# Scores of a 16-head attention: keys projected transposed, key norms moved into the exponential, fp32 matmuls on row halves, and a new order of the stages

### Which function is being tuned?

```python
kv = x @ Wkv                          # x is already layer-normed; k, v: 64 columns each
k, v = kv[..., :64], kv[..., 64:]
q = _layer_norm(x, gamma) @ Wq        # (b, 256, 16*64)
k = concatenate([null_k, k]); v = concatenate([null_v, v])   # 2 null keys: 258 keys
q = _l2norm(q) * q_scale
k = _l2norm(k) * k_scale
sim = einsum('bhid,bjd->bhij', q, k) * 8.0
sim = where(causal_mask, -max, sim)   # causal, the first 64 rows see the first 64 columns
out = einsum('bhij,bjd->bhid', softmax(sim), v)
return out.transpose(0, 2, 1, 3).reshape(b, n, 1024) @ Wout
```

### What does the change do?

- Keys are projected directly in transposed form, twice, into rows 0 to 63 and 64 to 127 of one bank, the null keys added by a matmul with the identity. They are not normalised: the key norms (squares summed by a matmul with ones) enter as the `scale` of the exponential. Values are projected from features that are already scaled by the layer norm.
- The high and low parts are gone. Queries are copied once from PSUM after transposition, and a score job is plain fp32 over 64 rows, head 0 of a pair on rows 0 to 63 and head 1 on rows 64 to 127, into two banks.
- The first quad is projected, normalised and transposed in two pairs of 2 heads. The sums that ScalarE accumulated in 8 pieces are gone.
- The order on every engine is new: quads 2 and 3 are projected between the score jobs, the last late job comes after the ends, and `Wout` is applied to tile 0 first for quads 0 to 2. The 14 matmuls on zeros ahead of the first scores and the 4 ahead of the query transposition are gone; 1 and 2 are put elsewhere.
- The third load of `wq` waits for the first.

```diff
-JOBS = [("wide", 0), ("wide", 1), ("late", 0), ("wide", 2), ("wide", 3), ("late", 1),
-        ("wide", 4), ("wide", 5), ("late", 2), ("wide", 6), ("wide", 7), ("late", 3), ("ends",)]
-JOB_BANKS = [1, 0, 4, 1, 0, 2, 3, 1, 0, 2, 3, 1, 0]
+JOBS = [("pair", 0), ("pair", 1), ("late", 0), ("even", 1), ("odd", 1), ("late", 1), ("even", 2), ("odd", 2), ("late", 2),
+        ("even", 3), ("odd", 3), ("ends", 0), ("late", 3)]
+JOB_SIMS = [1, 2, 3, 4, 4, 5, 6, 6, 7, 8, 8, 9, 10]
 RING = 4
-SUMMED_BY_ACT = 1
 LONG_FIRST = (1, 0)
-SPINS_START, SPINS_COPY, SPINS_QUERIES, SPINS_X, SPINS_HOP, SPINS_NORM, SPINS_EXP = 17, 6, 4, 3, 3, 3, 5
-SPINS_SIMS, SPINS_LATE, SPINS_MEANS, SPINS_GATES, SPINS_DOWN = 14, 14, 4, 3, 4
+SPINS_START, SPINS_ROWS, SPINS_COPY, SPINS_PAIR, SPINS_X, SPINS_HOP, SPINS_NORM, SPINS_EXP = 17, 1, 0, 2, 3, 3, 3, 5
+SPINS_LATE, SPINS_MEANS, SPINS_GATES, SPINS_DOWN = 14, 4, 3, 4
...
-        ring = [bank(f"ring{i}") for i in range(RING)]
-        two = bank("two", (P, 2, 512))
-        tr, yb = bank("tr"), bank("yb")
+        banks = bank("banks", (P, 8, 512))
+        ring = [banks[:, i] for i in range(RING)]
+        two, tr, yb = banks[:, 4:6], banks[:, 6], banks[:, 7]
+        score_banks = [banks[:, 0:2], banks[:, 2:4]]
...
+        pair_banks, pairT_banks = [ring[1][:, 0:SEQ], ring[2][:, 0:SEQ]], [ring[3], tr]
+        q_banks = [None, two[:, 1], yb, yb]
...
+            pool.wait_ge(s_first_ve, 1)
+            nc.gpsimd.tensor_tensor(rstd[:], ve[:], neghalf[:, 0:TILES], ALU.pow).then_inc(s_first_rstd, 1)
...
+            def pair_norms(c):
+                pool.wait_ge(s_pair_ss, c + 1)
+                nc.gpsimd.tensor_tensor(pair_rn[:, c].rearrange("p t h -> p (t h)"), pair_ss[:, c, 1].rearrange("p t h -> p (t h)"),
+                                        neghalf[:, 0:2 * TILES], ALU.pow).then_inc(s_pair_rn, 1)
...
-            query_norms(0)
+            pair_norms(0)
+            pair_norms(1)
             key_norms()
             query_norms(1)
-            key_rstds()
+            for j in range(3):
+                mask(j)
             query_norms(2)
             pool.wait_ge(s_ld_wq[2], 16)
             pool.dma_start(half[:], half_in).then_inc(s_ld_half, 16)
-            for j in range(3):
-                mask(j)
+            mask(3)
+            mask(4)
             query_norms(3)
-            for j in range(3, len(JOBS)):
+            mask(5)
+            for j in range(6, len(JOBS)):
                 mask(j)
...
+            def pair_sums(c):
+                dve.wait_ge(s_pair_sq, c + 1)
+                nc.vector.tensor_reduce(pair_ss[:, c, 0].rearrange("p t h -> p (t h)"),
+                                        pair_sq[:, c].rearrange("p (h d) -> p h d", d=DH), AX.X, ALU.add).then_inc(s_pair_ss_raw, 1)
+                dve.wait_ge(s_pair_ss_raw, c + 1)
+                dve.wait_ge(s_floor, 1)
+                tt(pair_ss[:, c, 1], pair_ss[:, c, 0], floor[:].unsqueeze(2).to_broadcast([P, TILES, 2]), ALU.max).then_inc(s_pair_ss, 1)
+
+            def pair_scaled(c):
+                dve.wait_ge(s_pair_rn, c + 1)
+                got = pair_banks[c].rearrange("p (h d) -> p h d", d=DH)
+                r = pair_rn[:, c].rearrange("p t h -> p (t h)").unsqueeze(2).to_broadcast([P, TILES * 2, DH])
+                tt(pair_qn[:, c].rearrange("p t (h d) -> p (t h) d", h=2), got, r, ALU.mult).then_inc(s_pair_qn, 1)
...
-            def query_rests(g):
-                src = (tr, yb)[g % 2][:].rearrange("p (j q) -> p j q", j=2)
-                for s in range(2):
-                    dve.wait_ge(s_q_hi, 2 * g + s + 1)
-                    own, other = slice(s * DH, s * DH + DH), slice(DH - s * DH, 2 * DH - s * DH)
-                    last = tt(q2[other, 2 * g:2 * g + 2, s, :], src[own], q2[own, 2 * g:2 * g + 2, s, :].bitcast(F32), ALU.subtract)
-                last.then_inc(s_q_lo, 1)
-
...
+            def pair_square(c):
+                act.wait_ge(s_pair_psum, c + 1)
+                activate(pair_sq[:, c], pair_banks[c], ACT.Square).then_inc(s_pair_sq, 1)
...
             def exps(j):
+                kind, g = JOBS[j]
+                src = score_banks[(JOB_SIMS[j] - 1) % 2]
+                act.wait_ge(s_sim, JOB_SIMS[j])
+                if kind == "pair":
+                    activate(p0[:, g], src[:, :, 0:MAIN], ACT.Exp, bias=shift[:], scale=krn[:, 0:1]).then_inc(s_exp, 1)
...
-            for g in range(QUADS):
-                query_square(g)
-            query_rounded(0)
-            key_rounded()
+                    k = int(kind == "odd")
+                    activate(p0[:, 2 * g:2 * g + 2, k], src[:, k, 0:2 * MAIN].rearrange("p (c q) -> p c q", c=2), ACT.Exp, bias=shift[:],
+                             scale=krn[:, 0:1]).then_inc(s_exp, 1)
+
+            pair_square(0)
+            pair_square(1)
+            key_square()
+            keys_taken()
+            query_square(1)
+            pair_taken(0)
+            pair_taken(1)
+            act.wait_ge(s_krn, 1)
             act.wait_ge(s_shift, 1)
-            for j in range(3):
+            exps(0)
+            exps(1)
+            query_square(2)
+            exps(2)
+            query_taken(1)
+            query_square(3)
+            exps(3)
+            exps(4)
+            query_taken(2)
+            exps(5)
+            exps(6)
+            exps(7)
+            query_taken(3)
+            for j in range(8, len(JOBS)):
                 exps(j)
-            query_rounded(1)
-            for j in range(3, 6):
-                exps(j)
-            query_rounded(2)
-            query_rounded(3)
-            for j in range(6, len(JOBS)):
-                exps(j)
+
+            act.wait_ge(s_oT_psum, QUADS)
+            act.wait_ge(s_oT, QUADS)
+            nc.scalar.copy(oT[:, PAIRS - 1, 0:MAIN], tr[:, MAIN:2 * MAIN]).then_inc(s_oT_act, 1)
...
             def project_keys():
+                for s in range(2):
+                    own = slice(s * DH, (s + 1) * DH)
+                    mm(ring[0][own, 0:3 * P], field(kvw, KVW_AT, "wkv")[:, 0:DH], xaT[:], True, False)
+                for s in range(2):
+                    own = slice(s * DH, (s + 1) * DH)
+                    last = mm(ring[0][own, 0:P], field(kvw, KVW_AT, "nullpad")[:, 0:DH], ident, False, True)
+                last.then_inc(s_kT_psum, 1)
...
+            def sims_pair(c):
+                if c == 0:
+                    pe.wait_ge(s_ksq, 1)
+                    pe.wait_ge(s_kT, 1)
+                pe.wait_ge(s_pair_qn, c + 1)
+                pe.wait_ge(s_pairT, c + 1)
+                for s in range(2):
+                    last = mm(score_banks[c][:, s, 0:MAIN], kT[half_rows(s), 0, :], qT[half_rows(s), c, 0:MAIN])
+                last.then_inc(s_sim, 1)
...
+            def sims_wide(g):
+                pe.wait_ge(s_exp, last_exp_of(2 * g))
+                pe.wait_ge(s_qT, g)
+                for j in range(2):
+                    for s in range(2):
+                        last = mm(score_banks[1][:, s, j * MAIN:(j + 1) * MAIN], kT[half_rows(s), 0, :], qT[half_rows(s), 2 * g + j, 0:MAIN])
+                last.then_inc(s_sim, 1)
...
-            spin(SPINS_COPY)
-            project_queries(0)
+            nc.tensor.transpose(ring[3][:, 0:P], qk_scale[:].to_broadcast([P, P]), ident).then_inc(s_qk_rows, 1)
+            for t in range(TILES):
+                pe.wait_ge(s_scaled, t + 1)
+                last = nc.tensor.transpose(two[:, 1, t * P:(t + 1) * P], scaled[:, t], ident)
+            last.then_inc(s_xaT_psum, 1)
+            spin(SPINS_ROWS, yb)
+            project_pair(0)
+            project_pair(1)
+            spin(SPINS_COPY, tr)
             project_keys()
-            pe.wait_ge(s_mv, 1)
-            mm(yb[:, 0:1], moved[:, 0:P], mv[:, 0, 1:2])
-            mm(yb[:, 1:2], moved[:, P:], mv[:, 0, 1:2], True, False)
-            mm(yb[:, 1:2], moved[:, 0:P], mv[:, 1, 1:2], False, True)
-            mm(yb[:, 2:3], moved[:, P:], mv[:, 1, 1:2]).then_inc(s_var_psum, 1)
-            project_queries(1)
-            project_queries(2)
-            project_queries(3)
-            pe.wait_ge(s_shift_chain, 1)
-            spin(SPINS_QUERIES, tr)
-            transpose_queries(0)
-            transpose_keys()
-            spin(SPINS_SIMS, ring[1])
-
-            def sims_of(g):
-                for j, job in enumerate(JOBS):
-                    if job in (("wide", 2 * g), ("wide", 2 * g + 1), ("late", g)):
-                        sims(j)
-
-            sims_of(0)
+            project_queries(1, 0)
+            project_queries(1, 1)
+            sum_keys()
+            transpose_pair(0)
+            project_values()
+            spin(SPINS_PAIR, tr)
+            transpose_pair(1)
+            sims_pair(0)
+            project_queries(2, 0)
+            sims_pair(1)
+            project_queries(2, 1)
+            sims_late(0)
             transpose_queries(1)
-            weigh(0)
-            sims_of(1)
+            def project_last():
```

(129 more changed lines are left out.)

304 lines of the change are left out of this document (133 added, 171 removed).

### Where does the old version spend its time?

How to read it: one execution, slowest core, us unless ns; L and a number is a source line. 1 busy time by engine, 2 the same in 40 slices (tenths; PEclk the granted TensorE clock), 3 DMA queues, 4 the chain that set the end, 5 groups by cost and what they waited for, 6 DMA issues and landing times.

```text
span 69.5 us, 1636 instructions; the slowest of 8 cores (67.9 to 69.5 us)
## 1 busy us (share of the span) xinstructions
PE 61.8 (89%) x602; PEld 50.3 (72%) x602; DVE 44.1 (63%) x148; ACT 33.1 (48%) x86; POOL 25.8 (37%) x58
## 2 busy tenths in 40 slices
PE   3989999779879979999999989999958999999950
PEld 2648998478658967897899857778936967777830
DVE  0073178799489499419653686999554439799820
ACT  2502117971945979930000234396202454699820
POOL 5600019999893804997000077300040001560000
DMA  0849770000079900101101111000000000000002
GB/s 0 166 84 332 221 269 31 0 0 5 9 123 157 199 12 19 28 19 28 37 10 28 28 25 32 0 0 9 0 0 0 0 0 0 0 0 0 9 0 76
DMA packets 3944, 3.40 MB, mean 49 GB/s; under 512 B 2272, under 2 KB 3424, under 8 KB 3936
## 3 DMA queue, kind: packets, MB, share of 16 engines
q1 hardware_dynamic: 3504, 2.38, 13.0%
q0 software_dynamic: 144, 0.85, 6.9%
q10 hardware_dynamic: 288, 0.07, 0.4%
HBM read 3.62 MB, written 0.13 MB: 54 GB/s over the span
## 4 chain that ended last, share of the span: by engine, by line
PE 73%; ACT 6%; DVE 6%; issue 5%; DMA 4%; POOL 2%; DVEq 0%; ACTq 0%
PE ring L908 27%; PE two L908 17%; PE yb L908 10%; PE tr L908 5%; DMA x_sb<-in_x 4%; PE tr L1025 3%; PE ring L1146 3%; ACT qsq L771 3%; PE ring L1055 2%; POOL rstd L307 1%; ACT p L792 1%; PE ring L1281 1%; POOL p L332 1%; DVE kn L477 1%; PE ring L1245 1%
## 5 line engine op out<-in xcount | busy, mean ns | idle before, releaser
L908 PE MATMUL ring<-idle 128*128 128x256 bf16 x59 | 9.6, 322 | 1.1 <-DVE idle L423 1.1
L307 POOL TENSOR_TENSOR rstd<-ve,neghalf 128x2 f32<-128x2 f32 x3 | 2.1, 705 | 21.7 <-DVE ve L408 21.7
L321 POOL TENSOR_TENSOR rn<-ss,neghalf 128x8 f32<-128x8 f32 x4 | 6.6, 1647 | 7.3 <-DVE ss L493 7.3
L908 PEld LDWEIGHTS ring<-idle 128*128 128x128 bf16 x59 | 6.7, 116 | 2.7 <-DVE idle L423 1.1
L908 PE MATMUL two<-vals,p 128*64 128x65 f32 x192 | 6.9, 225 | 0.2 <-POOL p L332 0.2
L792 ACT ACTIVATE p<-ring,shift 128x508 f32<-128x508 f32 x8 | 5.1, 684 | 3.7 <-PE ring L908 3.7
L908 PEld LDWEIGHTS two<-vals,p 128*64 128x64 f32 x192 | 6.1, 137 | 0.9 <-issue 0.6
L908 PE MATMUL ring<-q,k_hi 128*128 128x508 f32 (+3 forms) x14 | 5.2, 380 | 1.0 <-issue 1.0
L332 POOL TENSOR_SCALAR_AFFINE_SELECT p<-p 128x128 f32<-128x128 f32 (+1 forms) x16 | 4.3, 294 | 4.3 <-ACT p L792 4.1
L908 PE MATMUL ring<-q,k_lo 128*128 128x508 f32 (+3 forms) x14 | 4.9, 371 | 0.0
L819 ACT COPY x_sb<-ring 128x128 f32<-128x128 f32 x1 | 0.3, 267 | 8.8 <-PE ring L908 8.8
(11 more groups left out here) (253 smaller groups left out, 161.5 us busy)
## 6 DMA issues: line engine op xcount, KB each, us to landing
half<-in_half POOLq DMA_DIRECT2D x1, 832.0 KB, 8.5
wout<-in_wout SPq DMA_DIRECT2D x1, 512.0 KB, 6.3
late<-in_late SPq DMA_DIRECT2D x1, 396.0 KB, 7.7
wdn<-half SPq DMA_DIRECT2D x24, 16.0 KB, 1.8
wq<-in_wq SPq DMA_DIRECT2D x2, 128.0 KB, 4.1
wq<-in_wq SPq DMA_DIRECT2D x1, 256.0 KB, 4.2
kvw<-in_kvw SPq DMA_DIRECT2D x1, 129.5 KB, 4.0
x_sb<-in_x SPq DMA_DIRECT2D x1, 128.0 KB, 3.0
```

What stands on the lines that cost most here:

```text
L307: nc.gpsimd.tensor_tensor(rstd[:], ve[:], neghalf[:, 0:TILES], ALU.pow).then_inc(s_rstd, 1)
L321: nc.gpsimd.tensor_tensor(rn[:, g].rearrange("p t h -> p (t h)"), ss[:, g, 1].rearrange("p t h -> p (t h)"), neghalf[:], ALU.pow).then_inc ...
L908: return nc.tensor.matmul(out_, lhsT, rhs, start=start, stop=stop, skip_group_check=True)
```

### What were the times without the change?

| | |
|---|---|
| time, median of 3 (lowest to highest) | 71.23 us (70.81 to 71.39) |
| the profiled execution's own time | 71.54 us |
| its span, slowest core (all cores) | 69.5 us (67.9 to 69.5) |
| granted TensorE clock, all cores | 1.000 |
| TensorE matmul busy | 61.8 us, 89%, 602 instructions |
| VectorE busy | 44.1 us, 63%, 148 |
| ScalarE busy | 33.1 us, 48%, 86 |
| GpSimd busy | 25.8 us, 37%, 58 |
| chain that ended last | PE 73%, ACT 6%, DVE 6%, issue 5%, DMA 4%, POOL 2% |

### What did the forecast say?

Attention A was taken as bound by a chain up to the first weighing, then by TensorE; after the change GpSimd's queue holds that weighing. -4.0 + 1.0 - 0.5 + 0.3 = -3.2 us from 71.23 gives 68.0, taken as 67.8 us (66.0 to 69.8).

### What happened to the run time?

Change in run time: -1.1%.

The changed kernel takes 70.57 us (median of 4, 70.45 to 72.23) against 71.31 us of the kernel before on the same chip (70.81 to 71.52): ratio 0.989, 95% interval 0.986 to 0.993. It is faster, by 0.74 us, where 3.4 us were forecast. In some executions of any of these kernels a core or two take one to two microseconds longer; such slow executions, like the one of 72.23 us here, are left out of the ratios.

The account below looks back on a forecast made before the run.

Parts of the forecast that it names:

- The opening gains 4.0 us: Attention A up to the first weighing of values: first weighing moves from 18.53 us to about 14.5 us, held by GpSimd's norms.
- An earlier first weighing is an earlier end: Attention A: the 4.0 us won before the first weighing of values count fully towards the end; later stages only shift.
- Behind the first weighing: Rest of attention A: projections of the last two quads add 1.0 us, closed gaps save 0.5 us, new waits add 0.3 us.
- Two 64-row score matmuls cost as one: Scores in attention A: two plain fp32 halves of 254 columns start together, about 0.43 us, against 0.46 us per wide pair.
- the forecast's way to 73 us: Strongest opposing case: row halves run one after the other, each quad's scores take 1.3 us more, 5.2 us for four.

### Why was the prediction wrong?

The direction was right and the size was not: 67.8 us (66.0 to 69.8) was forecast, 70.57 us measured, a gain of 0.74 us (ratio 0.989, 0.986 to 0.993) instead of 3.4 us.

**The main cause.** The change took matmuls on zeros and waits out of TensorE's queue in attention A and put about as much matmul time back, and in the changed kernel that queue sets the end. Attention A took 32.74 us before and 32.61 us after on an undisturbed core of each kernel. The zeros went from 2.54 to 0.33 us and the waits from 2.14 to 0.95 us, but all other matmuls from 28.06 to 31.33 us, 3.3 us more. That TensorE sets the end was shown by taking work out: with the last quad's two projections 0.72 us cheaper, attention A ended 0.72 us earlier and no wait grew. Before the change it did not set the opening: with 18 of the zeros left out, the stretch from the first projection to the first weighing still took 11.2 us on a core whose clock did not fall. The removed zeros were no gain by themselves.

**Where TensorE's time went.** Matmuls of attention A by purpose, read from start to start (us; core 5 before, core 3 after):

| | before | after |
|---|---|---|
| on zeros | 2.54 | 0.33 |
| keys and values projected | 0.67 | 1.85 |
| keys transposed | 0.39 | 0 |
| queries projected | 3.54 | 4.34 |
| queries transposed | 2.17 | 2.41 |
| scores | 6.58 | 7.24 |
| matmuls of one column | 0.81 | 0.76 |
| transpositions of `x` and the scale | 0.57 | 0.98 |
| weighing | 7.33 | 7.36 |
| heads transposed | 2.12 | 2.26 |
| output projection | 3.90 | 4.11 |
| waits | 2.14 | 0.95 |

The queries are projected from the same columns as before and take 0.80 us more, the scores 0.66 us more. Keys and values take 1.18 us more: they are projected apart now, each with the null rows as matmuls of their own, and the keys twice. The one-column matmuls cost the same, variances of the rows before and key norms after.

Columns explain little of it. An estimate from what the records step inside a run (0.21 us for 256 fp32 columns or 508 columns of a high or low part, halves side by side) gives 22.9 us of streaming without the zeros before and 23.2 us after. The rest of the growth sits at changes of tile shape, among 128 rows, 64-row halves, 64-column halves and smaller: 14 of them before, 32 after. By the same estimate the steps into another shape hold 1.7 us more than their columns before and 3.6 us after, and the steps right behind them 0.7 and 2.2 us; all other steps lost 0.5 us. By this estimate eighteen more changes cost about 3.4 us, nearly 0.2 us each, which is as much as the whole growth.

Two runs priced a change apart from this. Four small matmuls over 64 rows cost 0.79 us more than the same four over 128 rows, 0.10 us a change. In the opening two score halves and a projection, alternating, took 0.63 us each, where their records step 0.43 us inside a run; with the alternation grouped, the same matmuls took 0.6 us less for four changes fewer. Changes to column halves were not varied by a run; the changed kernel's own steps into them are 0.10 us longer too (0.31 us from the last projection to the weighing, instead of 0.22 us).

**Step by step.**

- *The opening gains 4.0 us, since GpSimd's queue of norms (4.5 us) holds the first weighing until 14.5 us.* This step failed. The gain was 1.83 us on the median core (12.43 to 10.60 us), and the first weighing began at 16.2 us on the slowest one. The queue itself came as forecast: on an undisturbed core the norms took 4.5 us, ended at 12.97 us (13.3 us forecast), and the second quad was scaled at 13.69 us. But it was not on the path: with 3.7 us of these norms replaced by 0.2 us products the opening stayed at 10.6 us and the ratio at 0.989. TensorE was: it took up that quad only at 14.79 us, without having waited; from 6.5 to 20.2 us the chain holds nothing else, and with two blocks of projection cut from 0.63 to 0.21 us the first weighing came 0.83 us earlier. The prediction added up GpSimd's queue and never TensorE's for the same stretch, which holds the pairs, keys, values, key norms, transpositions and the projections of two more quads.
- *An earlier first weighing is an earlier end.* It is not by itself. When the opening alone was shortened by 0.83 us, the rest grew by 0.87 us: TensorE then stood 0.87 us, because the last quad is projected into a bank that VectorE had not copied out. With that copy moved ahead of one small VectorE instruction as well, the sum fell by 0.62 us. In the changed kernel the two queues meet within 0.1 us.
- *Behind the first weighing: 1.0 us for projections, 0.5 us less waiting, 0.3 us of new waits, in all 0.8 us.* The projection was right (1.03 us). The two old waits of 1.02 us in all went, and new ones of 0.66 us came, for scaled queries and a mask: 0.36 us less, where 0.2 us less was forecast. The stretch still grew by 1.67 us (20.35 to 22.02 us), because its other matmuls took 1.0 us more: scores 0.34 us, output projection 0.32 us, query transposition 0.27 us, heads 0.14 us. The sum put this term, the steps between shapes, at nothing.
- *Two 64-row score matmuls cost as one.* Right: the records start 6 ns apart, and the forecast's way to 73 us did not happen. What it missed is the change into and out of the halves.

**Why the slowest core gained more than the median one.** The span of the slowest core fell by 0.6 us, that of the median core from 68.42 to 68.08 us (to the start of the last instruction). The slow cores of the kernel before lost their time between the first transposition of `x` and the first projection of queries. This stretch took 1.23 us on five cores but 1.57, 1.98 and 2.10 us on three, whose first matmuls ran at half speed: the four records of the transposition spread over 1.08 us on the slowest core and 0.63 us on the fastest. From the first projection to the first weighing all eight took 11.2 us. After the change the stretch took 1.29 to 1.59 us, and the worst opening was 10.98 us. The stretch held eleven matmuls in a row before, six of them on zeros, and holds six with a wait for VectorE among them now, so a slow start has less to lengthen; that this is the reason was not tried.

### What carries over to other kernels?

When an engine's chain is shortened on a kernel whose TensorE is nearly full, add up TensorE's own program for the same stretch before believing the new start, and ask what an earlier start meets next; here the bank that VectorE had not freed took all of 0.83 us. Price matmuls by the start-to-start time of blocks, not by columns: each change between full rows, row halves and column halves cost at least 0.10 us here, nearly 0.2 us in the mean by the estimate above, so put matmuls of one shape in long runs; the scores on row halves took 0.66 us more than the high and low parts that they replaced. Matmuls on zeros gain nothing by being taken out of a wait, and on six of eight cores the clock fell when 18 of them were.

### What did the runs show of the hardware?

- A change of tile shape on TensorE: the step into the new shape is 0.10 us longer, and with fp32 blocks of 250 columns the step behind it too (0.31 instead of 0.21 us), so that an alternating block took 0.63 us instead of 0.43 us.
- Matmuls over 64-row halves on two banks ran in parallel without loss inside a run: the 4 score matmuls of 254 columns of a quad stream as 2.
- A VectorE maximum of 8 columns took 0.63 us and not 0.17 us beside a GpSimd mask of 512 columns; reordering two VectorE instructions removed it (0.16 us). The copy out of PSUM beside the same mask kept its 0.68 us.
- Behind waits of 1.08 and 0.95 us on TensorE the granted clock fell to 0.67 over 3 us on one core, and to 0.52 to 0.71 on five others; on a core with the same waits it stayed at 1.00. The kernel before lost 1.5 us without these 18 zeros.
- The fp32 matmuls of one column step 0.11 us a record, over 128 rows (eight records, 0.81 us with the step to the next) and over 64 rows (six, 0.76 us).
